# Delta-rule inversion levels on eight cores: products over all 128 columns instead of the 64 that are used

## What was changed

The products of the inversion levels take all 128 columns of the moving operand, where they took the 64 of the even or odd blocks; their outputs fill whole banks, and the second output of `level_up` goes to a bank of its own. VectorE reads the wanted blocks out of the full output (256 of 512 elements a row, as many as before). The number of products, of VectorE operations and of waits is the same.

```diff
-                self.y_bank, self.v_bank, self.z_bank = banks[4 * g + 3], banks[4 * g + 2], banks[4 * g]
+                self.y_bank, self.v_bank, self.z_bank, self.zT_bank = banks[4 * g + 3], banks[4 * g + 2], banks[4 * g], banks[4 * g + 1]
...
-        def packed(bank, n):
-            return bank.rearrange("p (t b m) -> p t b m", t=TPI, m=2 << n)
-
-        def half(bank, t):
-            return bank[:, t * P // 2:(t + 1) * P // 2]
...
-                        last = mm(half(B.y_bank, t), part(B.LT, t), block(part(B.Xi, t), n, 0), start=True, stop=True)
+                        last = mm(part(B.y_bank, t), part(B.LT, t), part(B.Xi, t), start=True, stop=True)
...
-                            mm(half(B.z_bank, t), part(B.XiT, t), block(part(B.Y[n], t), n, 0), start=True, stop=True)
+                            mm(part(B.z_bank, t), part(B.XiT, t), part(B.Y[n], t), start=True, stop=True)
                     for t in range(TPI):
-                        last = mm(half(B.z_bank, TPI + t), part(B.Y[n], t), block(part(B.XiT, t), n, 1), start=True, stop=True)
+                        last = mm(part(B.zT_bank, t), part(B.Y[n], t), part(B.XiT, t), start=True, stop=True)
...
-                    v.tensor_tensor(blocks(B.Y[n], n, 0), packed(B.y_bank[:, 0:STEP // 2], n), mask, ALU.mult).then_inc(B.s["Y"], 1)
+                    v.tensor_tensor(blocks(B.Y[n], n, 0), blocks(B.y_bank[:, :], n, 0), mask, ALU.mult).then_inc(B.s["Y"], 1)
...
-                        v.tensor_tensor(blocks(B.Xi, n, 0), blocks(B.Xi, n, 0), packed(B.z_bank[:, 0:STEP // 2], n), ALU.subtract).then_inc(B.s["X"], 1)
+                        v.tensor_tensor(blocks(B.Xi, n, 0), blocks(B.Xi, n, 0), blocks(B.z_bank[:, :], n, 0), ALU.subtract).then_inc(B.s["X"], 1)
...
-                    v.tensor_tensor(blocks(B.XiT, n, 1), blocks(B.XiT, n, 1), packed(B.z_bank[:, STEP // 2:], n), ALU.subtract).then_inc(B.s["XT"], 1)
+                    v.tensor_tensor(blocks(B.XiT, n, 1), blocks(B.XiT, n, 1), blocks(B.zT_bank[:, :], n, 1), ALU.subtract).then_inc(B.s["XT"], 1)
```

## The program it belongs to

```python
def step(S, inp):
    q_t, k_t, v_t, a_t, b_t = inp
    a = a_t[:, :, None]
    b = b_t[:, :, None]
    Sk = jnp.einsum('bij,bj->bi', S, k_t)
    S = a * (S - b * (Sk[:, :, None] * k_t[:, None, :])) + b * (v_t[:, :, None] * k_t[:, None, :])
    o = jnp.einsum('bi,bij->bj', q_t, S)
    return (S, o)
```

## Baseline

| | before |
|---|---|
| time, median of 2 runs | 465.44 us (463.85 to 467.04) |
| profiled execution: its time | 463.85 us |
| its span, slowest core (core 5) | 462.1 us |
| spans of the 8 cores | 442.1 to 462.1 us |
| mean granted clock of core 5 / of core 2 (442.1 us) | 0.862 / 0.937 |
| TensorE busy | 395.2 us, 86% of the span |
| VectorE busy | 292.2 us, 63% |
| ScalarE busy | 234.0 us, 51% |
| lines 1442, 1453, 1455 in the chain that ended last | 3% of the span each |
| records of those three lines | 272 (96, 80 and 96) of 2,121 |

### Profiler output for the unedited kernel

One profiled execution on the slowest core, in us unless ns is written; L12 is line 12 of the kernel. 1 busy time (PEld: TensorE's weight loads), 2 busy tenths in 40 slices (PEclk: granted clock), 3 DMA queues, 4 the chain that ended last, 5 costly groups with the idle time before them and its releaser, 6 DMA issues. The chain is left out here.

```text
span 462.1 us, 6157 instructions; the slowest of 8 cores (442.1 to 462.1 us)
## 1 busy us (share of the span) xinstructions
PE 395.2 (86%) x2121; PEld 319.6 (69%) x2121; DVE 292.2 (63%) x661; ACT 234.0 (51%) x471; POOL 192.1 (42%) x184
## 2 busy tenths in 40 slices
PE   0838748799997989799983999998887999899996
PEld 0312437567875768578862899998765778699996
DVE  3699959873588376566674634245677776645554
ACT  5725645856575746587441510021355777774330
POOL 1379423366664757455741607000201733243420
PEclk9967758989999999888885566687688999999999
DMA  6944500000000000000000890000020000000001
GB/s 154 266 138 96 163 1 1 0 1 1 1 2 0 1 0 1 1 1 0 1 0 1 265 271 10 0 1 0 2 91 2 0 2 2 1 1 1 1 0 48
DMA packets 18607, 17.69 MB, mean 38 GB/s; under 512 B 2768, under 2 KB 15024, under 8 KB 18448
## 3 DMA queue, kind: packets, MB, share of 16 engines
q1 hardware_dynamic: 18432, 17.23, 13.4%
q10 hardware_dynamic: 144, 0.07, 0.1%
HBM read 16.76 MB, written 0.52 MB: 37 GB/s over the span
## 5 line engine op out<-in xcount | busy, mean ns | idle before, releaser
L986 POOL TENSOR_TENSOR m_hT_low<-m_hs,m_hT_high 128x512 fp32r<-128x512 f32 x63 | 83.7, 1336 | 71.3 <-ACT m_hT_high L931 71.2
L1121 DVE TENSOR_TENSOR m_hs<-m_hs,bank 128x512 f32<-128x512 f32 x64 | 43.6, 683 | 53.7 <-ACT m_hs L925 29.6
L925 ACT ACTIVATE m_hs<-bank 128x512 f32<-128x512 f32 x64 | 38.5, 601 | 30.1 <-PE bank L134 29.7
L931 ACT CAST m_hT_high<-m_hs 128x512 fp32r<-128x512 f32 x64 | 39.5, 617 | 20.9 <-DVE m_hs L1121 20.7
L132 PE MATMUL bank<-m_xT_high,up_high 128*128 128x512 f32 x64 | 31.7, 495 | 4.0 <-DVE m_hs L1121 3.8
L132 PE MATMUL bank<-m_xT_high,gate_high 128*128 128x512 f32 x64 | 27.2, 425 | 2.7 <-DVE m_xT_low L1015 1.5
L870 PE MATMUL bank<-m_hT_high,down_high 128*128 128x512 f32 x64 | 26.4, 413 | 2.0 <-DVE m_hT_low L1199 2.0
L2109 DVE SCALAR_TENSOR_TENSOR second_work<-bank,kept_bu,second_work 128x256 f32<-128x256 f32 x32 | 14.0, 480 | 22.2 <-ACT second_work L1858 22.2
L1398 POOL CAST l_slots_high<-l_slots_now 128x512 fp32r<-128x512 f32 x8 | 4.9, 610 | 55.7 <-DVE l_slots_now L2012 55.7
L133 PE MATMUL bank<-m_xT_low,gate_high 128*128 128x512 f32 x64 | 26.6, 416 | 0.0
L134 PE MATMUL bank<-m_xT_high,up_low 128*128 128x512 f32 x64 | 26.6, 416 | 0.0
(11 more groups left out here) (502 smaller groups left out, 1160.1 us busy)
## 6 DMA issues: line engine op xcount, KB each, us to landing
wg<-in_Wg_dram SPq DMA_DIRECT2D x1, 2048.0 KB, 12.0
wu<-in_Wu_dram SPq DMA_DIRECT2D x1, 2048.0 KB, 20.7
stage<-in_w_gate_dram SPq DMA_DIRECT2D x4, 256.0 KB, 4.0
stage<-in_w_up_dram SPq DMA_DIRECT2D x4, 256.0 KB, 4.4
stage<-in_w_down_dram SPq DMA_DIRECT2D x4, 256.0 KB, 5.6
spread<-in_w_gate_dram SPq DMA_DIRECT2D x4, 256.0 KB, 4.7
spread<-in_w_up_dram SPq DMA_DIRECT2D x4, 256.0 KB, 5.2
spread<-in_w_down_dram SPq DMA_DIRECT2D x4, 256.0 KB, 6.5
```

The costliest lines, as they stand in the source:

```text
L925: nc.scalar.activation(hs[m % DEPTH][:, :], gate_bank[m % 2][:, :], ACT.Silu).then_inc(s["silu"], 1)
L931: nc.scalar.copy(hT[m % DEPTH][0][:, :], hu[m % DEPTH]).then_inc(s["hh"], 1)
L986: nc.gpsimd.tensor_tensor(hT[m % DEPTH][1][:, :], hu[m % DEPTH], hT[m % DEPTH][0][:, :].bitcast(F32), ALU.subtract).then_inc(s["h"], 1)
L1121: v.tensor_tensor(hu[m % DEPTH], hs[m % DEPTH][:, :], up_bank[m % 2][:, :], ALU.mult).then_inc(s["hu"], 1)
```

## Measured

The edit saved 3.2% of the run time.

| | before | after |
|---|---|---|
| time, median of all executions | 464.53 us (459.3 to 471.15, 13 runs) | 454.84 us (445.32 to 460.52, 14 runs) |
| ratio, undisturbed executions | | 0.968 (95% interval 0.9626 to 0.9733) |
| profiled execution: span of the slowest core | 462.1 us | 443.6 us |
| spans of the 8 cores | 442.1 to 462.1 us | 437.0 to 443.6 us |
| TensorE busy / VectorE busy | 395.2 / 292.2 us | 370.2 / 291.9 us |

The kernel became 3.2% faster.

What follows compares the result with a forecast made beforehand. The prediction took the slowest core to be bound by TensorE, its time per record and its clock, between 265 and 317 us. A clock gain of 8.5 us less a 4 us column price gave 461 us, range 455 to 468 us.

Steps and rivals of the forecast that it cites:

- Mechanism: In the inversion levels, doubled columns keep TensorE active in nearly all of each record, so clock 0.81 comes sooner and stays.
- The price of the columns: Doubling the columns of 272 TensorE records costs 0.013 to 0.016 us a record, about +4 us for all.
- The gain of the clock: Higher TensorE clock saves 6.5 us from 265 to 295 us and 2 us before 265: -8.5 us.
- the sum: Clock gain and column price together, all on the chain: -8.5 + 4 = -4.5 us.
- The rival: Clock ignores columns, or denser streams pull down cores at full clock; only the price stays: about 470 us; no separate chance.

## Review

### Why the prediction was wrong

The main cause of the measured outcome is TensorE's granted clock in the inversion levels. In the kernel before 146 of 232 core spans were of the class that falls from full clock to 0.50 (from 2.4 to 1.2 GHz) at some 275 to 280 us, for about 20 us or more, and have a median of 456.1 us, against 446.2 us of those at full clock that don't. With all 128 columns streaming, 2 of 112 were, both at a clock of 0.890 beside a neighbour at 0.879, and so perhaps rather cores at 0.81. As the time is that of the slowest of eight cores, one that falls is enough, and all 29 executions of the kernel before that were counted had at least one such core; now hardly any has.

- **Mechanism (more columns bring the clock up sooner and hold it): right.** The eight profiled cores after reach full clock by about 257 us, the four such cores before between 253 and 259 us. With 64 columns written into the new layout the ratio was 1.0016 (0.9958 to 1.0074). With all 128 columns streamed in another order (the wanted blocks first, so that VectorE reads packed blocks as before), six to eight cores of each execution took 440 to 445 us, and no clock of theirs is that of a fallen core.
- **The price of the columns, put at 4 us: this term failed.** I read it from neighbouring steps of the kernel before, 1.13 us with 128 columns against 1.00 with 64. Such neighbours share their ends: at full clock the same pair takes 0.95 + 0.84 = 1.79 us before and 0.89 + 0.89 = 1.78 us after. Over a longer stretch, from line 1442's first product of the second group to the end of its gate product, core 2 before took 273.62 to 285.46, or 11.84 us, and core 4 after 274.53 to 286.38, or 11.85 us, with 88 records of twice the columns between. At the clock of 0.50 the first `level_down` step and the projection behind it took 1.60 + 1.84 = 3.44 us in core 3 before and 1.71 + 1.75 = 3.46 us in core 4 after. The price is nil within these rows; what sets a record's 0.11 us there was not isolated.
- **The gain of the clock, put at 8.5 us: too small, and read from the wrong kind of core.** The slowest core of the profile before was at 0.81 at best, and I took this for the upper level of all. A core that can have 1.00 loses more in the fall: 19.96 us against 10.68 for the same steps. The medians of the cores give 456.1 - 446.2 = 9.9 us between cores that fall and cores that don't, and 446.2 - 442.4 = 3.8 us between the latter and those of the changed kernel. In the traces most cores that don't fall drop to 0.50 for a few microseconds at some 264 us instead; that cost 2.9 us in the one core where I followed it, and may be the larger part of the 3.8. Together 13.7 us, where the sum said 4.5. The five executions after without cores at 0.81 have a median of 446.06 us, and by the ratio the kernel before takes 446.06 / 0.968 = 460.8 us without them, 14.7 us more. For the cores with stretches at 0.81 the medians give 461.8 - 453.6 = 8.2 us: the 8.5 us fitted the kind of core that I read, but no core at 0.81 of the kernel after was traced.
- **Where the clock is decided: not in the prediction.** I counted the gain over the whole stretch from 250 to 295 us. With only the 24 products of levels 2 and 3 of the first group at 128 columns the kernel took 450.57 us, ratio 0.9763 (0.9718 to 0.9808); with levels 0 and 1 alone, 462.4 us. With all four at 128 it took 446.17 us, as with the full change, though every later step streamed 64.
- **The rival (the clock doesn't react, 470 us): didn't happen.** The other half of it, that denser streams pull down the cores at full clock, isn't seen either: all eight profiled cores after are at 1.00 from 265 to 295 us. The level of 0.81 came in nine of 14 executions after; of the 13 of the kernel before that ran beside them, nine took over 463 us, and in the 29 others every execution over 463 us had such cores.
- **The range, 455 to 468 us:** the 454.84 us lie just under it, but this nearness is luck: it comes from the nine executions with cores at 0.81. The five without them took 445 to 448 us, far under the range.

That the clock follows recent activity agrees with the Trainium skill (page "TensorE: Matmul & The Clock Gate", Part 1, "What's actually happening"), which says that the clock is set by how busy TensorE has been recently. In core 3 before, the profile's busy time was 10.00 of 10 us at 0.50, so that share alone does not tell which way the clock goes.

What stays open: the late levels at 128 columns alone also keep the clock (451.01 us), and so do `level_down` alone (448.61) and `level_up` alone (450.13). Any of these additions in or around the steps at 265 to 275 us was enough. What the clock gate counts, and why with 64 columns some cores fall and others don't, isn't shown. The ten profiled cores that fell from full clock did so 0.6 to 2.5 us after TensorE's one idle gap of 0.7 us there, a wait for VectorE, which makes the second group's first inverse. Cores that didn't fall have the same gap (0.7 us in core 2 before, 0.6 us in core 4 after), so it isn't enough by itself; whether it is part of the cause stays open, as no run shortened it.

### What to carry to other kernels

A full row of busy TensorE isn't proof of full clock: look at the granted clock of every core, not of the slowest alone, and count how many of them fall in the same place. Where small float32 products stream only 64 columns, wider moving operands can cost nothing (11.84 against 11.85 us here) and hold the clock; a few of them just ahead of where it falls may do most of it (24 products brought a ratio of 0.9763, all 136 one of 0.968). The price of a change is better read over a long stretch than from two neighbouring steps: here the neighbours said 4 us and the stretch said none. And when the time is that of the slowest of many cores, an event that hits most cores at random costs its full price nearly always.

### What the runs showed of the hardware

- The clock fell to 0.50 on cores whose TensorE the profile shows busy but for a gap of 0.7 us, and stayed there for 20 us of busy TensorE; in the same program and the same execution it didn't fall on others (cores 3 and 2 before, 453.0 and 442.1 us).
- With float32 products of 64 columns the clock was that of a fallen core in 146 of 232 core spans, with 128 columns in 2 of 112.
- The steps of eight float32 records with 64 columns take mostly 0.84 to 0.93 us at full clock, those with 128 columns mostly 0.89 us.
- A long-lived level of 0.81 came to pairs of neighbouring cores: 0, 1, 4 and 5 in the profile before. The Trainium skill (page "TensorE: Matmul & The Clock Gate", Part 1, its note on a peak-current limiter) names this level, 13/16, for a whole die once three of its cores run dense products; here half a die had it, and the other half was at 1.00.
